# One transformer block chain on eight cores: attention, norm and weight-preparation programs written anew

## The edit

The list of steps is gone; each engine has its program written out. The changes in it:

- wkv, wq and wo are used as fp32 operands (no high and low parts), and so are the first norm's output and the attention output.
- The additions of the residual after wo and after wproj are matmuls of the identity with the residual into the same bank; the norm reads the bank.
- EPS comes into the variance through three more values given to the aggregation.
- Head attention goes by 12 sets of two head pairs, with values made by four 128-column products a set; a set's score, turn and value steps are interleaved one by one.
- The 8-bit grid is kept as bf16; an accumulating DMA issued by GpSimd adds it back. Two of wproj's lower parts are made by an accumulating DMA from the weight in HBM onto the negated high part.
- The second attention's query constant is added in the score bank by matmuls.
- The weights load in another order, the small tables from ScalarE's queue.

```diff
-            for name, src in (("wo", wo), ("gate", gate_w), ("wfc", wfc), ("up", up_w), ("wproj", wproj),
-                              ("down", down_w), ("wvb", w_v), ("wout", w_out_t), ("wqkb", w_qk_t)):
+            for name, src in (("wkv", wkv), ("wq", wq), ("wo", wo), ("wfc", wfc), ("wqkb", w_qk_t), ("wproj", wproj),
+                              ("gate", gate_w), ("up", up_w), ("down", down_w), ("wvb", w_v), ("wout", w_out_t)):
...
 # GpSimd
+            def drop_grid(name, c):
+                pool.wait_ge(E("lifted"), EIGHT_BIT_BEFORE[name] + c + 1)
+                pool.dma_start(chunk(raw[name], c, 2), lift[name][c][:, :], accum_op=ALU.add)\
+                    .then_inc(E(f"{name}_dropped{c}"), 16)
+            def proj_low(c):
+                pool.wait_ge(E("wproj_neg"), c + 1)
+                src = wproj[4 * P * c:4 * P * c + 4 * P, :].rearrange("(k p) n -> p k n", p=P)
+                pool.dma_start(w["wproj"][1][:, 4 * c:4 * c + 4, :], src, accum_op=ALU.add)\
+                    .then_inc(E(f"wproj_lo{c}"), 16)
+            variance_power(2, 0)
+            drop_grid("gate", 0)
+            proj_low(0)
+            variance_power(2, 1)
+            drop_grid("gate", 1)
+            proj_low(1)
+            drop_grid("up", 0)
+            drop_grid("up", 1)
+            drop_grid("down", 0)
+            variance_power(3, 0)
+            drop_grid("down", 1)
+            variance_power(3, 1)
...
 # ScalarE
+            round_fc(0)
+            maxima(0, 0, 0)
+            exps(0, 1)
+            maxima(1, 4, 0)
+            exps(2, 3)
+            round_fc(1)
+            maxima(2, 0, 1)
+            exps(4, 5, 6, 7, 8, 9, 10, 11)
...
+            def undo(name, c):
+                act.wait_ge(E(f"{name}_dropped{c}"), 16)
+                act.activation(chunk(raw[name], c, 2), chunk(raw[name], c, 2), ACT.Copy, scale=OVER)\
+                    .then_inc(E("over"), 1)
+                act.wait_ge(E("over"), EIGHT_BIT_BEFORE[name] + c + 1)
+                act.activation(chunk(w8[name], c, 2), chunk(raw[name], c, 2), ACT.Copy, scale=UNDO)\
+                    .then_inc(E(name), 1)
+            undo("gate", 0)
+            undo("gate", 1)
+            undo("up", 0)
+            undo("up", 1)
...
 # VectorE, between the head attention and the second norm
+            dve.wait_ge(E("ta"), 1)
+            normalise(1, 0, 4, 0, HEADS)
+            dve.wait_ge(E("pv"), 2)
+            dve.tensor_copy(att_raw[1][:, 0:2 * P], banks[3][:, 0:2 * P]).then_inc(E("raw"), 1)
+            dve.wait_ge(E("ts"), 1)
+            dve.tensor_copy(ao[:, :, tokens(0)], blocks(banks[5][:, 0:H], KT)).then_inc(E("ao"), 1)
+            dve.wait_ge(E("ta"), 2)
+            normalise(2, 1, 6, 0, HEADS // 2)
+            lifted("gate", 0)
+            lifted("gate", 1)
+            dve.wait_ge(E("wo"), 1)
+            stats(2, 0, wo_out[0])
...
+            def lifted(name, c):
+                upper = chunk(raw[name], c, 2).bitcast(I16).rearrange("p (n t) -> p n t", t=2)[:, :, 1]
+                dve.tensor_scalar(lift[name][c][:, :].bitcast(I16), upper, 0x7F80, None, ALU.bitwise_and)\
+                    .then_inc(E("binade"), 1)
+                dve.wait_ge(E("binade"), EIGHT_BIT_BEFORE[name] + c + 1)
+                dve.tensor_scalar(lift[name][c][:, :], lift[name][c][:, :], LEAST_BINADE, LIFT, ALU.max, ALU.mult)\
+                    .then_inc(E("lift"), 1)
+            def lift_on(name, c):
+                dve.tensor_tensor(chunk(raw[name], c, 2), chunk(raw[name], c, 2), lift[name][c][:, :], ALU.subtract)\
+                    .then_inc(E("lifted"), 1)
...
 # TensorE
+            accumulate([(banks[3][0:VT.stop, 0:S], raw["wkv"][:, k, :], in_full[:, k, :]) for k in range(KT)])\
+                .then_inc(E("k"), 1)
+            for r in range(KT):
+                accumulate([(banks[(4, 6)[r]][:, 0:S], raw["wq"][:, k, tile(r)], in_full[:, k, :]) for k in range(KT)])\
+                    .then_inc(E("q"), 1)
...
+            def values(t, b):
+                i, s, kh = keys_of(t)
+                for j in range(4):
+                    ins = pe.matmul(banks[b][32 * j:32 * j + 32, tile(s)], vaug[:, kh, :], probs[t][:, tile(j)],
+                                    start=(kh == 0), stop=(i == 0 or kh == 1))
+                return ins
+            def head_output(i, b, first=True, last=True, residual=base1):
+                return accumulate([(banks[b][:, 0:H], ident[:, :], residual[:, i, :])]
+                                  + [(banks[b][:, 0:H], ao[:, k, tokens(i)], raw["wo"][:, k, :]) for k in range(KT)],
+                                  first=first, last=last)
...
+            pe.wait_ge(E("wproj_hi"), 4)
+            pe.wait_ge(E("wproj_lo0"), 16)
+            project(0, 0)
+            project(0, 1)
+            project(1, 0)
+            pe.wait_ge(E("wproj_lo1"), 16)
```

More of the change, by code:

```diff
@@ L102 @@
-CHUNKS = {"gate": 2, "up": 2, "down": 2, "wfc": 4, "wproj": 4}
-RAW_ONLY = ("wqkb", "wvb", "wout")
+SM = (3, 4, 6)
+ST = (0, 1, 2)
+FC = (5, 6, 0, 7)
+PROJ = (1, 3)
+EIGHT_BIT_BEFORE = {"gate": 0, "up": 2, "down": 4}
+GATED_BEFORE = {3: 0, 5: MT_FF}
+GU = ((4, 2), (1, 3), (0, 7))
+GV = ((3, 0), (1, 7), (4, 2))
+DOWN = (5, 6)
 def build(nc, x, columns, rows, wq, wkv, wo, wfc, wproj, w_qk_t, w_v, w_out_t, gate_w, up_w, down_w, out):
@@ L125, in build @@
         raw = {n: sb(f"{n}_raw", s) for n, s in (shapes | shapes8).items()}
[L126 to L135, removed]
+        w = {n: [sb(f"{n}_{part}", shapes[n], F32R) for part in ("hi", "lo")] for n in ("wfc", "wproj")}
+        g_hi, vw_hi, pb_hi, mqk_hi = (w["wfc"][0][:, :, S * n:S * n + S] for n in range(4))
+        g_lo, vw_lo, pb_lo, mqk_lo = (w["wfc"][1][:, :, S * n:S * n + S] for n in range(4))
+        mqk = [mqk_hi, mqk_lo]
+        wvo = [sb(f"wvo_{part}", [P, KT, H], F32R) for part in ("hi", "lo")]
         w8 = {n: sb(f"{n}_8bit", s, F32R) for n, s in shapes8.items()}
-        grid = sb("grid", [P, KT * FF])
+        lift = {n: [sb(f"{n}_lift{c}", [P, FF], BF16) for c in range(2)] for n in shapes8}
         col_table = sb("columns", [P, sum(n for _, n in COLUMNS)])
@@ L353, in build @@
-        FILLS = [(s, i, r) for (s, i), parts in ITEMS if (s, i) in BANK for r in parts or range(parts_of(s, i))]
-        before, held = {}, {}
-        for s, i, r in FILLS:
-            b = BANK[(s, i)][r] if isinstance(BANK[(s, i)], tuple) else BANK[(s, i)]
-            before[(s, i, r)] = held.get(b)
-            held[b] = (s, i, r)
+        bnst = sb("bnst", [P, HALVES, 9])
+        mv = sb("mv", [P, HALVES, 2])
+        mv1 = sb("mv1", [P, HALVES, 2])
+        veps = sb("veps", [P, 2, HALVES])
@@ L498, in _ @@
-            act.wait_ge(consts_ok, 1)
+            act.dma_start(col_table[:, :], columns).then_inc(E("loaded_columns"), 16)
+            act.dma_start(row_table[:, :], rows.partition_broadcast(P)).then_inc(E("loaded_rows"), 16)
+            act.wait_ge(E("ident"), 1)
             for odd in range(2):
@@ new lines, in _, with stack, round_fc @@
+            act.wait_ge(E("selk"), 1)
+            act.activation(kst[0:STACK, :, :], blocks(banks[7][0:STACK, :], 2), ACT.Copy).then_inc(E("kst"), 1)
+            def stack(r, b):
+                act.wait_ge(E("selq"), r + 1)
+                act.activation(qst[0:STACK, 2 * r:2 * r + 2, :], blocks(banks[b][0:STACK, :], 2), ACT.Copy)\
+                    .then_inc(E("qst_odd"), 1)
+            def round_fc(c):
+                act.wait_ge(E("loaded_wfc"), 16)
+                act.activation(chunk(w["wfc"][0], c, 4), chunk(raw["wfc"], c, 4), ACT.Copy).then_inc(E("wfc_hi"), 1)
@@ new lines, in keep, with gated @@
+            def keep(i):
+                act.wait_ge(E(f"hn_{i}"), 3)
+                act.activation(cur2[:, i, :], banks[PROJ[i]][:, 0:H], ACT.Copy).then_inc(E("cur2"), 1)
+            split(3, 0, 0)
+            keep(0)
+            act.wait_ge(E("mqk"), 1)
+            act.activation(mqk[0], blocks(banks[6][:, :], KT), ACT.Copy, scale=H ** -0.5).then_inc(E("mqk_hi"), 1)
+            split(3, 1, 7)
+            keep(1)
+            def gated(n, pairs):
+                for t in range(MT_FF + 1):
+                    if t < MT_FF:
+                        act.wait_ge(E("gate_made"), GATED_BEFORE[n] + t + 1)
+                        act.activation(silu[:, t, :], banks[pairs[t % 3][0]][:, 0:S], ACT.Silu,
+                                       scale=col["gate_scale"][:, t:t + 1]).then_inc(E("silu"), 1)
+                    if t > 0:
+                        act.wait_ge(E("fuse"), GATED_BEFORE[n] + t)
+                        act.activation(mid_hi[:, t - 1, :], full[:, t - 1, :], ACT.Copy).then_inc(E("fhi"), 1)
@@ new lines, in _ @@
+            stats(3, 0, proj_out[0])
+            norm(3, 0, proj_out[0])
+            dve.wait_ge(E("proj"), 2)
+            stats(3, 1, proj_out[1])
+            split_low(3, 0)
+            norm(3, 1, proj_out[1])
+            undo("down", 0)
+            split_second(3, 7, 5)
```

(188 more changed lines are left out.)

1494 lines of the change are left out of this document (598 added, 896 removed), and 8 rows, old and new, of tables (BANK, DVE_PREP).

## What the kernel has to compute

```python
def _quantized_matmul(x, w, scale):            # gate, up, down
    wq = w.astype(jnp.float8_e4m3fn).astype(x.dtype)
    return jnp.einsum('bsi,io->bso', x, wq) * scale

def attn_a(x):                                 # 16 query heads of 16, one key/value head
    h = ln(x, ln1_g, ln1_b); q = h @ wq + bq; k, v = split(h @ wkv + bkv)
    probs = softmax(causal(q @ k.T * 16 ** -0.5))
    x = (probs @ v) @ wo + bo + x
    h = gelu(ln(x, ln2_g, ln2_b) @ wfc + bfc)  # 256 -> 1024
    return h @ wproj + bproj + x

def attn_b(x):                                 # one head of 256
    q, k, v = split(x @ w_qkv.T + b_qkv)
    return (softmax(q @ k.T / 16) @ v) @ w_out.T + b_out

def ffn(x):                                    # 256 -> 768 -> 256
    return qmm(silu(qmm(x, gate)) * qmm(x, up), down)

x = x + attn_a(layernorm(x))
x = x + ffn(layernorm(x))
x = x + attn_b(layernorm(x))
x = x + ffn(layernorm(x))
```

## Where the time went without the edit

| what | value |
|---|---|
| time, median of 3 runs | 112.31 us (111.57 to 113.49) |
| span of the profiled execution, slowest core | 109.7 us (cores 107.8 to 109.7) |
| PE busy | 91.6 us (84%) |
| PE weight loads busy | 69.7 us (64%) |
| DVE busy | 82.7 us (75%) |
| ACT busy | 53.7 us (49%) |
| POOL busy | 46.5 us (42%) |
| granted TensorE clock, mean of the cores | 0.931 to 0.969 |

### Profiler output for the unedited kernel

One profiled execution on the slowest core, in us unless ns is written; L12 is line 12 of the kernel. 1 busy time (PEld: TensorE's weight loads), 2 busy tenths in 40 slices (PEclk: granted clock), 3 DMA queues, 4 the chain that ended last, 5 costly groups with the idle time before them and its releaser, 6 DMA issues.

```text
span 109.7 us, 1730 instructions; the slowest of 8 cores (107.8 to 109.7 us)
## 1 busy us (share of the span) xinstructions
PE 91.6 (84%) x574; PEld 69.7 (64%) x574; DVE 82.7 (75%) x186; ACT 53.7 (49%) x114; POOL 46.5 (42%) x59
## 2 busy tenths in 40 slices
PE   6958959888992599849739999999987998999970
PEld 2227846544260387549639959899736996569970
DVE  4677369957979998799999783699786368847861
ACT  4362954999992132617980001448702328238710
POOL 6646806279999905992650022170044000300000
PEclk9999999999999679999995999999998599999997
DMA  2798999999200000000000000000000000000002
GB/s 75 142 155 235 317 313 330 301 254 309 93 0 0 0 0 0 3 6 0 0 0 0 0 0 6 0 0 0 0 0 0 6 0 0 3 0 0 6 0 96
DMA packets 5145, 7.26 MB, mean 66 GB/s; under 512 B 656, under 2 KB 3984, under 8 KB 5136
## 3 DMA queue, kind: packets, MB, share of 16 engines
q1 hardware_dynamic: 5136, 7.15, 23.3%
HBM read 6.88 MB, written 0.26 MB: 65 GB/s over the span
## 4 chain that ended last, share of the span: by engine, by line
PE 42%; DVE 16%; DMA 12%; POOL 9%; issue 8%; ACT 6%; SPq 3%; POOLq 1%
PE bank L879 36%; DMA wfc_raw<-in_wfc 12%; PE bank L954 3%; POOL rstd L443 3%; DVE hn L703 3%; POOL probs L482 3%; SPq L383 2%; PE bank L932 2%; POOL gate_raw L434 2%; ACT wfc_hi L496 2%; ACT probs L568 2%; DVE grid L647 2%; DVE base L838 1%; DVE grid L652 1%; POOL wfc_lo L429 1%
## 5 line engine op out<-in xcount | busy, mean ns | idle before, releaser
L443 POOL TENSOR_TENSOR rstd<-veps,neg_half 128x1 f32<-128x1 f32 x10 | 6.0, 608 | 30.6 <-DVE veps L698 30.6
L932 PE MATMUL bank<-zeros_b 128*128 128x512 bf16 x60 | 18.1, 434 | 1.1 <-DVE zeros_b L662 1.1
L536 ACT ACTIVATE in_hi<-bank 128x256 fp32r<-128x256 f32 x6 | 2.3, 384 | 18.3 <-PE bank L954 18.3
L932 PEld LDWEIGHTS bank<-zeros_b 128*128 128x128 bf16 x60 | 6.1, 108 | 7.2 <-issue 2.5
L778 DVE TENSOR_REDUCE m<-bank 128x2 f32<-128x512 f32 (+1 forms) x12 | 7.4, 680 | 0.5 <-PE bank L1016 0.5
L826 DVE SCALAR_TENSOR_TENSOR wfc_raw<-bank,columns,wproj_raw 128x256 f32<-128x256 f32 x12 | 5.7, 480 | 2.0 <-ACT wproj_raw L611 1.5
L879 PE MATMUL bank<-wproj_hi,mid_hi 128*128 128x256 f32 x16 | 5.1, 336 | 2.4 <-issue 2.4
L611 ACT ACTIVATE wproj_raw<-bank,columns 128x256 f32<-128x256 f32 x12 | 5.6, 468 | 3.0 <-PE bank L879 2.9
L568 ACT ACTIVATE probs<-bank 128x512 f32<-128x512 f32 x12 | 6.5, 600 | 0.3 <-PE bank L1042 0.2
L434 POOL TENSOR_TENSOR down_raw<-down_raw,grid 128x768 f32<-128x768 f32 x2 | 3.7, 1833 | 6.5 <-DVE down_raw L656 6.5
L615 ACT ACTIVATE mid_hi<-wfc_raw 128x256 fp32r<-128x256 f32 x12 | 5.0, 414 | 2.4 <-DVE wfc_raw L826 2.4
(11 more groups left out here) (216 smaller groups left out, 291.3 us busy)
## 6 DMA issues: line engine op xcount, KB each, us to landing
wfc_raw<-in_wfc SPq DMA_DIRECT2D x1, 1024.0 KB, 13.3
wproj_raw<-in_wproj SPq DMA_DIRECT2D x1, 1024.0 KB, 17.7
gate_raw<-in_gate_w SPq DMA_DIRECT2D x1, 768.0 KB, 10.4
up_raw<-in_up_w SPq DMA_DIRECT2D x1, 768.0 KB, 14.4
down_raw<-in_down_w SPq DMA_DIRECT2D x1, 768.0 KB, 18.6
rows<-in_rows SPq DMA_DIRECT2D x1, 512.0 KB, 7.2
wqkb_raw<-in_w_qk_t SPq DMA_DIRECT2D x1, 512.0 KB, 9.9
x_in<-in_x SPq DMA_DIRECT2D x2, 128.0 KB, 2.1
```

The lines of the kernel that those rows point to most:

```text
L443: pool.tensor_tensor(rstd[:, i, c:c + 1], veps[:, i, c:c + 1], neg_half[:, :], ALU.pow)\
L932: pe.matmul(bank(step, i)[:, :], zeros_b[:, :], zeros_b[:, :].unsqueeze(1).broadcast_to([P, 4, P]), start=True, stop=True)
```

## Measured

Run time went up by 6.8%.

The changed kernel took 119.41 us (median, 118.9 to 120.41), the kernel before beside it 112.84 us (111.57 to 113.49). The ratio is 1.068, 95% interval 1.058 to 1.078: slower by 6.8%. The forecast was 101.6 us.

What follows compares the result with a forecast made beforehand. It took the kernel as a chain of short stages, each held by whichever engine is last. Terms written as summing to -9.7 took 112.3 to about 102.6, a further microsecond to 101.6 us, range 96 to 108.

Steps and rivals of the forecast that it cites:

- further microsecond: Across the kernel: vector passes no longer compete with GpSimd, allowed one microsecond more off, from about 102.6 to 101.6 us.
- The two gated blocks stay: Gated blocks: TensorE-bound (9.98 of 10.00 from 69 us on) and keeping their products, so no change in time.
- Projections without a split: Projections: making them without a split into high and low parts takes about 1.5 us off.
- wfc's four roundings out of the attention's way: Head attention: four wfc roundings (2.19 us) stand ahead of a copy the shifted scores need; moving them takes about 2.2 off.
- The grid passes out of the normalisation's way: After head attention: normalisation waits behind two VectorE grid passes (2.17 and 1.50); moving them, with attention output unsplit, 5 us off.
- the second norm without GpSimd's competition: Second and third norms: GpSimd's subtractions become DMAs, residual additions and variance steps leave the chain; 3.5 us off together.
- fp32 products with the residual as a third term: TensorE's products: using fp32 operands and adding the residual as a third term costs 1 us more.
- Accumulating DMAs and ScalarE's undoing passes: Before the first gated block: accumulating DMAs and ScalarE's eight undoing passes cost 1.5 us more.
- Second attention: Second attention: shorter softmax constants take 1 us off.
- The way to the other side: Third norm: eight accumulating DMAs at 2 us each precede its powers and land late, making about 115; slower had 0.07.

## Looking back

### Why the prediction was wrong

The forecast was 101.6 us (96 to 108), faster with a chance of 0.83; measured were 119.4 us against 112.8, slower by 6.8%. The main cause of the loss is the place of one GpSimd operation: the power that makes the second norm's first reciprocal deviation stands behind two subtractions for wfc that can't start before ScalarE has loaded a table, copied turned weights and rounded wfc. With that power moved ahead of the subtractions, and nothing else, the ratio to the kernel before fell from 1.068 to 1.019 (113.2 us). Two smaller causes: with the tables' loads put back behind x it fell to 1.042, and with wproj's lower parts made by GpSimd instead of an accumulating DMA to 1.058, the latter within overlapping intervals. All three edits together gave 0.984 (109.5 us): 8.4 points or about 9.4 us off, more than the loss. That is still about 8 us above the forecast, about what the head attention missed by: it took 5.6 us longer (median over the cores), where 2.2 less were forecast.

The forecast's sum is wrong as well: its terms add up to -10.7, not to the -9.7 written down. 112.3 less 10.7 is 101.6, so the further microsecond that was then taken off was already in it.

Step by step; a median is one over the eight cores:

- **The two gated blocks stay.** On the slowest cores the first block took 9.7 us against 8.8, with the same 69 products, at a granted clock of 0.82 in the profiled execution; with the three edits 8.2 at full clock. Right.
- **Projections without a split, -1.5 us.** This step failed as the change was made. The first score came at 16.5 us for 14.3 (medians), on the slowest core 3.5 us later, because x's second half landed there 6.1 us after its issue, beside the row tables that ScalarE's queue now loads at the start (512 KB written); VectorE was idle 3.09 us for it, and 0.60 to 1.99 on the other cores. The change's description named the move of the tables, and the forecast gave it no price. With it undone the first score comes at 13.3, 1.0 earlier than before.
- **wfc's four roundings out of the attention's way, -2.2 us.** This step failed. The roundings left, but the attention took 21.1 us on every core, where it had taken 17.0 on the core whose rows the forecast read and 15.5 to 15.8 on the other seven; so most of the cores had less to gain than that one. TensorE is busy for 18.97 us of it, and was for 14.63: the value products take 4.3 us for 2.8, and the first half's output product with its residual (1.6 us) and transposes moved into it. The forecast took a wait out of a stretch and left out the work put in.
- **The grid passes out of the normalisation's way, -5 us, and the second norm without GpSimd's competition, most of -3.5.** This step failed too. The normalised heads do go through at once and a half's low part takes 0.42 us instead of 1.18 (2.36 for two), but the stretch from the last value product to the first fc product did not shrink (17.3 us for 16.4 on the slowest cores, medians 17.2 and 16.8), since the late power took the gain: VectorE idle for 5.05 us, TensorE for 5.27, and then its next products at a lower clock (a residual product 1.06 us against 0.59). With the power alone moved the stretch is 11.4 us, with the three edits 12.4. So these waits did come out, and the forecast didn't check what in GpSimd's new program stands ahead of the power. Attention and this stretch together took 32.3 to 33.4 us before, 37.8 to 38.9 in the changed kernel, 32.5 with the power moved and 33.5 with the three edits; -2.2, -5 and some 2.5 of the 3.5, about -9.7, were forecast. TensorE alone was busy for 26.75 of the 33.4 us, so such a gain also needed less work for TensorE, and there is more (27.89 with the three edits).
- **fp32 products with the residual as a third term, +1 us.** Too small by about 3 us of TensorE's work. The output products of both halves took 2.1 us before (39.03 to 41.08). Now each half's is made twice, the second time into wproj's bank, and each has the residual: with the three edits, at full clock, 1.3 us in the attention and 4.0 behind it (38.00 to 41.99). The products of keys, values and queries take 3.3 us for 2.3. Not all of it is in the time: in that run TensorE was then idle for 2.02 us before its next transpose.
- **Accumulating DMAs and ScalarE's undoing passes, +1.5 us.** From the first fc to the first gate product it was 21.5 us for 22.8 on the slowest cores (medians 20.3 and 22.7), with what the forecast takes off at the third norm in it; the two can't be told apart. The DMA onto wproj's lower part took 6.93 us to land and TensorE waited 2.83 for it (1.58 to 2.55 on the other cores), but with it gone the eight undoing passes (63.5 to 70.0 us) set the pace, and only 0.9 point came off.
- **Second attention, -1 us.** This gain did not show. From the last down product to the end it was 30.6 us for 31.2, but the slowest core before ran part of it at a lower clock (0.92 granted). At full clock, on six cores before and on all after, this stretch up to TensorE's last product went from 25.6 to 26.7 us. What makes the 1.1 us stays open.
- **The way to the other side** was GpSimd's program order, but put at the third norm and at eight DMA issues of 2 us each; and 16 us on top of the savings makes 117.6, not the 115 written down. An issue held GpSimd for 0.85 to 1.44 us and didn't delay the third norm (GpSimd was idle for 1.62 us before its first power, with seven of the eight issued); the second norm, behind two subtractions, was the one that counted. The right kind of cause, at the wrong place and with a chance (0.07) far too small for a rewrite whose queues had not been walked. That its time is near the measured one is luck.
- **A further microsecond for vector passes without GpSimd beside them.** With the edits, where GpSimd again subtracts, a grid pass took 1.32 us where it takes 0.36 alone, so the effect is real, but in that run it was not what ended the stretch.

That the three placements cover the loss is shown by the run with all three (8.4 points, and 4.9, 0.9 and 2.6 alone, against a loss of 6.8); why the remaining gain is 1.6% and not 10% is read from the traces (attention of 21.1 us) and was not tried by an experiment.

### What to carry to other kernels

In a kernel whose engines run hand-written programs, price a change by walking each engine's new program in order: for every short operation on the main chain (here a power of 0.55 us) ask what stands ahead of it, what that waits for, and through which other engine. A wait taken out of a stretch is only worth what the stretch ends up doing instead, so add up the work that the change moves in. And try a suspected placement alone, by moving a line: one such move was worth 5.5 us here, while the more conspicuous DMA of 6.93 us on the chain was worth 1 us, as another chain of nearly equal length lay under it. Last, compare stretches over all cores before pricing them from the slowest one: here the head attention of that core was 17.0 us, and 15.5 to 15.8 on the others.

### What the hardware showed beyond the expectation

- **VectorE shut out by GpSimd for a row of instructions.** A 128x768 16-bit pass of VectorE took 7.20 us instead of 0.57 while GpSimd ran four 128x512 subtractions, with a DMA issue between them, without a gap. The Trainium skill, "SBUF — State Buffer", section "SBUF: two separate sides", says that the port pair which the two engines share is, for VectorE passes in a two-port mode or with two SBUF inputs, an exclusive lock held for a whole instruction, and that the other engine fully blocks. That the pass stops agrees with this row; on seven of eight cores it did not get in between GpSimd's instructions either, so it lasted as long as the whole row of them. Moving the second half's power ahead, which put these two side by side, gained nothing (ratio 0.995 against 0.984, in overlapping intervals).
- **An accumulating DMA of 512 KB took 6.9 to 7.0 us from issue to landing**, and GpSimd was held for 1.31 to 1.33 us to issue it. The Trainium skill, "DMA: Bandwidth & Descriptors", section "Anatomy of one DMA — SWDGE (gpsimd) path", gives about 2.0 us and the bytes at 436 GB/s for a DMA from GpSimd, which makes an estimate of 3.2 us for this size; the measured time of this accumulating one, with others under way beside it, is twice that, and decides.
- **A transfer on another queue delayed the first one.** x in two transfers of 128 KB took a median of 2.1 us to land on the slowest core of the kernel before, and 4.3 in the changed kernel with the row tables beside it from ScalarE's queue, 6.1 for the later one. With the tables alone moved back, VectorE's wait for the second half of x, which had been between 0.60 and 3.09 us on the eight cores, was at most 0.70.
